# Twelve groups of experts placed anew in the attention periods, and SyncE's store and load one piece later

### What does this kernel compute?

```python
xn = _layernorm(x)
s = _L0_attn_ref(xn, ...)                   # masked attention, two passes of scores
g = _silu(_L0_ffn_ref(xn, ...))
x = x + s * g
xn = _layernorm(x)
s = _L1_attn_ref(xn, ...)                   # windowed attention, then an MLP
g = _silu(_L1_ffn_ref(xn, ...))
x = x + s * g

# _L0_ffn_ref (the second layer's is alike, with relu and the first-best expert)
for i in range(NUM_EXPERTS):
    h = gelu(flat_x @ w1[i] + b1[i])        # 128 -> 512
    y = h @ w2[i] + b2[i]                   # 512 -> 128
    out = where((e_star == i)[:, None], y, out)
```

### What was edited?

The twelve groups stand at other (period, unit) places: three, four, four and one of them in periods 0 to 3, where it was five, three, three and one. SyncE stores group g and loads group g + 2 two units behind the group's own unit in its order, where it was one. Nothing else differs; both layers use the same places.

```diff
-        GROUP_AT = {(0, 0): 0, (0, 2): 1, (0, 4): 2, (0, 6): 3, (0, 8): 4, (1, 2): 5, (1, 5): 6, (1, 8): 7,
-                    (2, 2): 8, (2, 5): 9, (2, 8): 10, (3, 2): 11}
+        GROUP_AT = {(0, 1): 0, (0, 4): 1, (0, 7): 2, (1, 0): 3, (1, 3): 4, (1, 6): 5, (1, 8): 6, (2, 0): 7, (2, 3): 8,
+                    (2, 6): 9, (2, 8): 10, (3, 2): 11}
...
-                        if (b, k - 1) in GROUP_AT:
-                            g = GROUP_AT[b, k - 1]
+                        if (b, k - 2) in GROUP_AT:
+                            g = GROUP_AT[b, k - 2]
                             ex.store(sp, g)
                             if g + 2 < NG:
                                 ex.load(sp, g + 2)
```

### What does the profiler show before the change?

One profiled execution on the slowest core, in us unless ns is written; L12 is line 12 of the kernel. 1 busy time (PEld: TensorE's weight loads), 2 busy tenths in 40 slices (PEclk: granted clock), 3 DMA queues, 4 the chain that ended last, 5 costly groups with the idle time before them and its releaser, 6 DMA issues.

```text
span 905.3 us, 16721 instructions
## 1 busy us (share of the span) xinstructions
PE 551.0 (61%) x7002; PEld 401.7 (44%) x7002; DVE 355.2 (39%) x791; ACT 261.1 (29%) x360; POOL 101.7 (11%) x113
## 2 busy tenths in 40 slices
PE   0263067476777678736365225778886888882644
PEld 0261046354545445413264014656655676561323
DVE  0226247457454645510556405253252233111342
ACT  0012035125454545404210002133232223221322
POOL 1112400000000000060110700000000000015000
PEclk9999998678696886557555558697887856555768
DMA  7200653543632522040000375655247000001001
GB/s 222 48 0 15 114 169 100 163 103 87 112 93 46 110 75 29 1 82 4 1 0 1 75 158 109 155 158 164 62 71 160 16 8 3 11 11 38 1 0 46
DMA packets 53006, 63.82 MB, mean 70 GB/s; under 512 B 11210, under 2 KB 44282, under 8 KB 52922
## 3 DMA queue, kind: packets, MB, share of 16 engines
q1 hardware_dynamic: 50472, 57.04, 27.6%
q0 software_dynamic: 2464, 5.77, 2.3%
HBM read 38.60 MB, written 8.26 MB: 52 GB/s over the span
## 4 chain that ended last, share of the span: by engine, by line
PE 44%; DVE 14%; issue 13%; SPq 11%; ACT 8%; DMA 5%; POOL 2%; another core or an unknown queue 2%; POOLq 0%; DVEq 0%; ACTq 0%
SPq L431 6%; PE ps_turn L467 5%; PE ps_turn L476 4%; DMA xg<-sorted_x 3%; SPq L204 3%; PE ps_proj L1107 2%; PE ps_score L1092 2%; PE ps_score L1404 2%; PE ps_proj L679 2%; PE ps_proj L352 2%; PE ps_proj L355 2%; PE ps_score L1066 2%; POOL moe L1506 2%; PE ps_proj L1410 2%
## 5 line engine op out<-in xcount | busy, mean ns | idle before, releaser
L467 PE MATMUL ps_turn<-xgT,wblock 128*128 128x128 f32 x384 | 71.7, 362 | 17.6 <-ACT xgT L484 17.6
L467 PEld LDWEIGHTS ps_turn<-xgT,wblock 128*128 128x128 f32 x384 | 66.0, 267 | 25.1 <-ACT xgT L484 25.1
L476 PE MATMUL ps_turn<-wblock,hT 128*128 128x128 f32 x384 | 61.4, 326 | 14.4 <-ACT hT L487 14.4
L1237 DVE TENSOR_REDUCE gm<-ps_score 128x16 f32<-128x1024 f32 x32 | 39.0, 1223 | 77.5 <-PE ps_score L1066 77.5
L509 POOL TENSOR_TENSOR ys<-ys,wblock 128x256 f32<-128x256 f32 x24 | 17.4, 724 | 462.4 <-ACT ys L493 462.4
L830 DVE TENSOR_REDUCE gm<-ps_score 128x8 f32<-128x1024 f32 x32 | 39.1, 1223 | 71.4 <-ACT pT L752 71.3
L476 PEld LDWEIGHTS ps_turn<-wblock,hT 128*128 128x128 f32 x384 | 56.6, 234 | 19.7 <-ACT hT L487 18.1
L501 DVE TENSOR_TENSOR hT<-ps_turn,wblock 128x512 f32<-128x512 f32 x48 | 32.7, 689 | 63.4 <-PE ps_turn L467 63.2
L487 ACT ACTIVATE hT<-hT 128x1024 f32<-128x1024 f32 x24 | 25.4, 1056 | 91.6 <-DVE hT L501 91.6
L346 PE MATMUL ps_turn<-ident,xs 128*128 128x128 f32 x32 | 8.7, 435 | 66.3 <-DVE xs L312 66.3
L760 ACT ACTIVATE pT<-ps_score 128x1024 f32<-128x1024 f32 x32 | 32.7, 1024 | 48.2 <-PE ps_score L666 29.3
(11 more groups left out here) (282 smaller groups left out, 1082.0 us busy)
## 6 DMA issues: line engine op xcount, KB each, us to landing
wblock<-in_L_we SPq DMA_DIRECT2D x48, 578.0 KB, 4.5
qT<-xs SPq DMA_DIRECT2D x48, 64.0 KB
kT<-xl SPq DMA_DIRECT2D x48, 64.0 KB
xg<-sorted_x SPq DMA_DIRECT2D x24, 128.0 KB, 5.7
sorted_y<-ys SPq DMA_DIRECT2D x24, 128.0 KB, 2.5
xlT<-xn SPq DMA_DIRECT2D x48, 64.0 KB
eq<-xs SPq DMA_DIRECT2D x36, 64.0 KB
sorted_x<-moe POOLq DMA_DIRECT2D x2, 768.0 KB, 7.7
```

Of the source, the lines that this page charges most:

```text
L467: ins = te.matmul(bank[:, c * P:(c + 1) * P], w1[:, 2 * (g % 2) + n, c * P:(c + 1) * P], xgT[:, n, :], start=True, stop=True)
L476: ins = te.matmul(EX[:, n * P:(n + 1) * P], hT[:, n, c * P:(c + 1) * P], w2[:, 2 * (g % 2) + n, c * D:(c + 1) * D], start=(c == 0), stop=( ...
L1237: nc.vector.tensor_reduce(gm[:, b % 2, :].rearrange("p (a m r) -> p a m r", a=2, m=NU)[:, :, m, :], SLOT[PLACE["p1", b, m] % 2].rearrange( ...
```

### How fast was the old version?

| | before |
|---|---|
| median of 3 runs | 920.19 us (917.23 to 1149.14) |
| profiled execution | 907.22 us, span 905.3 us |
| PE busy | 551.0 us, 61% |
| PEld busy | 401.7 us, 44% |
| DVE busy | 355.2 us, 39% |
| ACT busy | 261.1 us, 29% |
| POOL busy | 101.7 us, 11% |
| granted TensorE clock, mean | 0.733 |
| transfers of expert weights | 48 of 578.0 KB |
| shares of the chain that ended last | PE 44%, DVE 14%, issue 13%, SyncE's queue 11%, ACT 8%, DMA 5% |

### What was predicted before the run?

The prediction took TensorE's fixed order, unit by unit, to set the end whenever VectorE or a transfer doesn't stop it. Nearly all of 5.3 + 9.1 = 14.4 us and most of 2.4 us would go: 920 - 17 = 903 us, range 888 to 920.

### Faster or slower?

The edit cost 0.87% of the run time.

The kernel with the change takes 924.87 us (median of 28 runs, 912.83 to 930.63) against 914.37 us for the kernel before in the same runs. A few runs of each kernel fall in a slower state, and the ratio compares the others: 1.0087, with a 95% interval of 1.0060 to 1.0114. That is slower by 0.9%, a small loss, clear of the noise. The profiled executions lie 15.7 us apart (spans 905.3 and 921.0 us), more than the medians do, so the trace shows where the time went rather than how much it is.

The account below looks back on a forecast made before the run.

Parts of the forecast that it names:

- about 17 us: TensorE's waits in both layers: nearly all of 14.4 us for loads and most of 2.4 us for fitness rows would go.
- 14.4 us of it as waits for loads: TensorE's waits for group loads, 5.3 us in the first layer and 9.1 us in the second; nearly all would go.
- at least five units: Two groups and more lie between a load and its use, at least five units, less two after which SyncE loads.
- both packings of the second layer's period 0 come before the first store: SyncE's order in the second layer's period 0: the packings of q and k would no longer split two loads.
- That period 0 had too many groups, and that spreading them pays: Period 0 of each attention: three groups instead of five, four in the two periods behind, cutting waits for loads, 14.4 us.
- The 2.4 us for the first layer's fitness rows: TensorE's first-layer wait for packed fitness rows, issued by SyncE behind another store and load; most of 2.4 us would go.
- a later store in periods 1 and 2: SyncE would pack the fitness rows ahead of the late store in periods 1 and 2, saving most of 2.4 us.
- The 9.1 us of waits in the second layer: TensorE's waits for loads there; the fourth group's load left at 569.79 and took 9.34 us before the group began.
- The strongest way to slower: If VectorE's reductions hold period 0, four moved groups of 7.0 us add 28 us where TensorE is full: 931 us.

### Why was the prediction wrong?

**The main cause.** The whole change is slower by 0.9% because of the later slot in SyncE's order. The slot put stores of finished groups, and the loads tied to them, behind both packings of a batch's q and k. With the new places and the old slot the kernel took 893.5 us, and with the later slot 924.87 us, with the same program on the other four engines. TensorE's wait for loads was 9.8 us in the one and 44.9 us in the other. The slot alone, on the old places, cost 10.9 us (925.34 against 914.47).

**The step that failed.** The forecast was 903 us, 920 at most as its range went: about 17 us would go, 14.4 us of it as waits for loads, since at least five units lie between a group and the next one in its buffers, less two for the slot. By the same count the kernel before had as much: four units less one, three units in both. And the count is of units of the loop, where SyncE has only a list of transfers and waits to work off in order. One unit later is nothing where no packing lies between, and a whole packing where one does: 7.94 us for 12 transfers in the profile of the kernel with the change, and a wait for VectorE's split ahead of them (2.5 us ahead of the two packings there). Instead of falling by 14.4 us, the wait for loads rose from 14.4 to 44.9 us. In the second layer the group at the start of a period was ready at 599.0 us and stored at 613.00. The prediction even named one such spot, that both packings of the second layer's period 0 come before the first store, and took it for a gain because they no longer split two loads. The group served by that store's load waited 8.00 us. This one wait comes with the places, as it was 7.69 us with the earlier slot; the other four add up to 36.9 us, where the earlier slot leaves 2.1 us beside it.

**The other terms.** That period 0 had too many groups, and that spreading them pays, held: the places alone brought 914.47 to 893.5 us, 21.0 us. The forecast's 17 us was near by its sum but not by its terms. Of the waits, the one for loads fell by only 4.6 us (14.4 to 9.8). Two that the sum had left out fell by 8.3 us (TensorE for the activated hidden rows, 14.4 to 6.1) and by 12.8 us (for the first layer's attention output, 21.4 to 8.6), and one rose by 9.4 us (for the turned tokens, 17.6 to 27.0). The 2.4 us for the first layer's fitness rows went as forecast, in the kernel with the change as well (13.0 to 10.6 us in total), but not for the reason given, a later store in periods 1 and 2. The rows that were waited for are packed at the end of period 0. There a group's store still goes ahead of them with the change (170.38 us), and their packing starts at 173.53 us where it was 187.94, since no group stands at unit 8 any more. The places alone took this wait away too, with the slot as before (10.5 us in total).

**Two readings to set right.** The 9.1 us of waits in the second layer were tied to the fourth group's load, but that group waited only 2.23 us; the third waited 6.58 us, for a load issued between the two packings. And the forecast started at 920 us, from three runs of the kernel before; 28 runs give 914.37, so the miss is larger by 5.8 us than the forecast time shows.

**The strongest way to slower** was named as full units in periods 1 and 2, at 931 us. The time came out on that side, but not by that way: the places alone are faster by 21.0 us, so whatever the moved groups cost where they went was less than they gave.

**What tells the causes apart** is the run with new places and stores ahead of the packing: 880.8 us, 44.1 us below the whole change, with 1.5 us left of the wait for loads. There was no conflict between the places and the loads, only one of order in SyncE's list.

### What carries over to other kernels?

When one engine issues all transfers in order, a store that frees a buffer and the load behind it wait for every transfer and every semaphore that stands ahead of them, 14 us for the group that was ready at 599.0 us here. Count a prefetch's distance in that list, in microseconds of issue and waits, and not in units of the loop. Compare, in the trace, when a result is ready with when its store leaves; a gap that a batch of packing fills is the place to move the store, and what the store then pushes back has to be looked at too.

### What did the runs show of the hardware that was not expected?

A wait on TensorE can cost more than its length: behind one the granted clock was lower. The two kernels with the new places and the earlier slot, one with stores and loads behind the packing and one with them ahead of it, ran the same stretch of the second layer's period 0 in 24.7 us each. Then one waited 7.69 us for a load and the other did not wait. The windows of each (stretch, length, busy times of the five engines, granted clock, DMA share, GB/s), first the one with the wait, whose second window begins where the wait ends; the second and third windows hold about the same work in both:

```profile
528.90:553.60 24.70, 20.26 (x388) 14.93 (x380) 15.35 (x19) 7.33 (x12) 1.44 (x2) 0.91 0.61 122
561.30:573.00 11.70, 9.54 (x70) 8.02 (x70) 2.62 (x7) 1.82 (x3) 0.58 (x1) 0.50 0.23 74
573.00:600.00 27.00, 23.70 (x340) 18.74 (x336) 13.00 (x17) 10.17 (x14) 0.87 (x2) 0.66 0.60 142
```

```profile
533.30:558.00 24.70, 20.27 (x391) 14.90 (x380) 15.35 (x19) 7.33 (x12) 1.44 (x2) 0.91 0.68 160
558.10:566.90 8.80, 6.56 (x75) 5.74 (x69) 3.84 (x8) 1.82 (x3) 0.09 (x1) 0.81 0.90 197
566.90:590.30 23.40, 18.28 (x352) 14.22 (x336) 13.08 (x17) 10.04 (x14) 1.36 (x2) 0.93 0.59 174
```

Behind the wait the clock was 0.50, its lower level of 1.2 GHz, where it was 0.81 without a wait, and it stayed lower in the stretch behind that (0.66 against 0.93). The two windows took 38.7 us with the wait ahead of them and 32.2 us without it, so in this pair of executions 6.5 us came on top of the wait. The Trainium skill, "TensorE: Matmul & The Clock Gate", section "HAM oscillation — how this bites in real kernels", describes waits for transfers after which the next matmuls start at the lower clock; these rows agree. It is not so behind every wait. In the kernel with the change the clock was 0.68 in the 10.8 us ahead of the first layer's wait of 8.99 us and 0.72 in the 11.1 us behind it:

```profile
221.00:231.80 10.80, 8.49 (x86) 6.17 (x86) 5.17 (x10) 5.74 (x8) 0.73 (x1) 0.68 0.72 93
240.88:252.00 11.12, 10.03 (x76) 7.39 (x76) 3.00 (x8) 5.93 (x8) 0.00 (x0) 0.72 0.12 46
```

How much of the 12.7 us between the medians of the two kernels the clock makes, beside the 8.3 us of waits, was not measured by itself.
